# A conditioned adapter on one core: down_beta's load moves to another DMA queue

**Profiler page.** One profiled execution on the slowest core, in us unless ns is written; L12 is line 12 of the kernel. 1 busy time (PEld: TensorE's weight loads), 2 busy tenths in 40 slices (PEclk: granted clock), 3 DMA queues, 4 the chain that ended last, 5 costly groups with the idle time before them and its releaser, 6 DMA issues. The chain is left out here.

```text
span 41.5 us, 1112 instructions
## 1 busy us (share of the span) xinstructions
PE 35.1 (85%) x377; PEld 24.4 (59%) x377; DVE 28.1 (68%) x51; ACT 27.7 (67%) x72; POOL 30.3 (73%) x38
## 2 busy tenths in 40 slices
PE   0999968999999999999999999999999955993000
PEld 0997646675777665748755865566698421680000
DVE  2000330654691969988889997799999899999300
ACT  0195414137889969997997599798699779970000
POOL 3200060748299999999999999898999999999000
PEclk9999999999999999999999999999999999999999
DMA  0196999999999998100660700920840570396891
GB/s 0 43 278 148 280 312 328 333 391 339 403 399 395 410 399 304 63 24 18 235 253 14 255 0 8 410 95 0 332 182 0 237 284 0 150 377 239 306 391 61
DMA packets 4406, 9.02 MB, mean 217 GB/s; under 512 B 1008, under 2 KB 1456, under 8 KB 4400
## 3 DMA queue, kind: packets, MB, share of 16 engines
q1 hardware_dynamic: 3872, 8.49, 54.9%
q10 hardware_dynamic: 528, 0.46, 3.6%
HBM read 4.75 MB, written 4.19 MB: 215 GB/s over the span
## 5 line engine op out<-in xcount | busy, mean ns | idle before, releaser
L171 POOL TENSOR_TENSOR out_sb<-out_sb,ub_part 128x512 f32<-128x512 f32 x14 | 17.7, 1280 | 0.3
L263 ACT ACTIVATE ub_part<-ub,act_sum 128x256 f32<-128x256 f32 x29 | 13.1, 497 | 0.1
L373 DVE TENSOR_TENSOR up_ps<-up_ps,ug 128x512 f32<-128x512 f32 x14 | 9.5, 697 | 2.3 <-ACT act_sum L253 2.1
L237 ACT ACTIVATE xT<-xT_ps 128x512 f32<-128x512 f32 (+1 forms) x11 | 8.6, 784 | 3.0 <-PE xT_ps L487 2.8
L187 POOL TENSOR_TENSOR chunk_sum<-xT 128x256 f32<-128x256 f32 (+1 forms) x6 | 5.5, 914 | 6.2 <-ACT xT L237 6.1
L504 PE MATMUL down_ps<-xT,dp_sb 128*64 128x128 f32 (+1 forms) x88 | 9.3, 331 | 0.5 <-DMA dp_sb<-in_L_cond_down_project 0.5
L383 DVE SCALAR_TENSOR_TENSOR out_sb<-x_sb,up_ps 128x512 f32<-128x512 f32 x14 | 9.4, 681 | 0.3
L541 PE MATMUL up_ps<-up_sb,act 64*128 64x257 f32 x56 | 8.9, 414 | 0.0
L164 POOL TENSOR_TENSOR down_sum<-scaled 128x128 f32<-128x128 f32 (+1 forms) x11 | 6.4, 584 | 0.8 <-DVE scaled L352 0.6
L487 PEld LDWEIGHTS xT_ps<-ident,x_sb 64*128 64x128 f32 x128 | 5.6, 143 | 1.8 <-issue 1.1
L504 PEld LDWEIGHTS down_ps<-xT,dp_sb 128*64 128x64 f32 x88 | 5.0, 136 | 2.6 <-DVE scaled L352 0.7
(11 more groups left out here) (41 smaller groups left out, 18.7 us busy)
## 6 DMA issues: line engine op xcount, KB each, us to landing
x_sb<-in_x SPq DMA_DIRECT2D x5, 512.0 KB, 7.3
out<-out_sb SPq DMA_DIRECT2D x4, 512.0 KB, 2.8
out<-out_sb SPq DMA_DIRECT2D x7, 256.0 KB, 2.0
x_sb<-in_x SPq DMA_DIRECT2D x6, 256.0 KB, 4.5
out<-out_sb ACTq DMA_DIRECT2D x1, 256.0 KB, 2.3
up_sb<-in_L_cond_up_project ACTq DMA_DIRECT2D x2, 64.0 KB, 3.7
up_cond<-in_L_cond_up_gamma SPq DMA_DIRECT2D x1, 128.0 KB, 4.2
up_cond<-in_L_cond_up_beta SPq DMA_DIRECT2D x1, 128.0 KB, 4.0
```

Of the source, the lines that this page charges most:

```text
L171: nc.gpsimd.tensor_tensor(out_sb[:, tiles, :], out_sb[:, tiles, :], ub_part[:, BY_POOL.index(n) % UB_SLOTS], ALU.add).then_inc(out_ready, 1)
L237: nc.scalar.activation(xT[:, g % 2, 0:2 * cols].rearrange("d (m r p) -> d r m p", r=2, p=HALF), xT_ps[:, :, 0:cols].rearrange("d r (m p) - ...
L263: nc.scalar.activation(ub_part[:, i % UB_SLOTS, j, :], ub[:, :], ACT.Copy, scale=act_sum[:, n, j:j + 1]).then_inc(ub_part_ready, 1)
L373: nc.vector.tensor_tensor(scaled_to, block_ps, ug[:, :].unsqueeze(1).to_broadcast([P, 2, D]), ALU.mult).then_inc(ug_part_ready, 1)
```

**Starting point.**

| | before |
|---|---|
| time, median of 3 runs | 45.06 us (43.3, 45.14, 45.06) |
| the profiled execution's own time | 43.39 us |
| its span, first to last instruction | 41.5 us |
| PE / PEld busy | 35.1 us / 24.4 us |
| DVE / ACT / POOL busy | 28.1 / 27.7 / 30.3 us |
| granted TensorE clock | 1.00 of full speed throughout |
| moved by DMA | 9.02 MB |

**Reference program.**

```python
dg = conditions @ down_gamma      # 64 x 64
db = conditions @ down_beta       # 64 x 64
ug = conditions @ up_gamma        # 64 x 256
ub = conditions @ up_beta         # 64 x 256
w_down = down_project[None, :, :] * dg[:, None, :] + db[:, None, :]
act = relu(einsum('bsd,bdh->bsh', x, w_down))
w_up = up_project[None, :, :] * ug[:, None, :] + ub[:, None, :]
out = x + (einsum('bsh,bhd->bsd', act, w_up) + x)
```

**Change tried.** down_beta is no longer issued by SyncE's queue between x group 0 and down_project, but by ScalarE's queue, behind down_gamma. In SyncE's queue, down_project and all that stands behind it move up by one place.

```diff
@@ block.sync
                 if g == 0:
-                    sp.dma_start(down_cond[:, 1, :], down_beta).then_inc(down_cond_in, 16)
                     sp.dma_start(dp_sb[:, :, :], down_project.rearrange("(c p) h -> p c h", p=P)).then_inc(dp_in, 16)
@@ block.scalar
             act_e.dma_start(cond_sb[:, :], cond).then_inc(cond_in, 16)
             act_e.dma_start(down_cond[:, 0, :], down_gamma).then_inc(down_cond_in, 16)
+            act_e.dma_start(down_cond[:, 1, :], down_beta).then_inc(down_cond_in, 16)
             act_e.wait_ge(ones_ready, 1)
```

**Forecast.** The prediction took arrivals and TensorE's fixed order as the bound; one 0.42 us issue less ahead of down_project would bring 0 to 0.3 us, 0.25 likely, to the end: 45.06 - 0.25 = 44.8 us, range 43.1 to 45.3.

**After the run.** Change in run time: +4.3%.

The changed kernel took 46.78 us (median of 6 runs, 45.22 to 47.16) against 44.14 us for the kernel before (median of 6, 43.3 to 45.14). It is slower: the ratio is 1.0432, with a 95% interval of 1.0371 to 1.0492. The times of either kernel fall into two groups about 1.6 us apart (before: 43.3 to 43.6 and 44.7 to 45.1; after: 45.2 to 45.4 and 46.7 to 47.2): lower against lower or upper against upper, after is 1.9 us longer; the ratio compares the lower groups, and the trace of after comes from its upper group, that of before from its lower one.

A forecast was written before the change was run, and what follows sets the result against it.

The forecast's parts named there:

- The step that failed: the flight of down_beta: ScalarE's queue: issued at 1.91 us behind down_gamma, down_beta lands at 4.5 to 4.6, just ahead of products starting at 4.66.
- strongest counter-case: Coefficient products: down_beta flies 3.9 us, lands at 5.8, costs net 0.6 us, giving 45.7; slower by over 2%: chance 0.08.
- The gain that was forecast, 0.25 us: First down product gains about 0.2 us, transposes of x group 1 about 0.25; 0 to 0.3 in sum, 0.25 likely.
- down_project did come early: SyncE's queue: down_project starts about 0.45 us earlier and, its flight unchanged, is there at about 5.1 us.
- waited for ScalarE's copy of xT: First down product: its next bound is the first copy of xT, ending at 5.35 us.
- still waited 0.27 us for x: Transposes of x group 1: they follow about 0.25 us earlier, and x no longer holds them (wait before: 0.35 us).
- The step that held, with the other sign: From 20 us on: GpSimd (4.00 of 4.00 us) and VectorE (3.79) carry an early gain to the end, unless a wait eats it.
- The spread of the times: Times of before lie at 43.3 and 45.1 us; a median at the lower would read as faster whatever the change does.

**Why the prediction was wrong.**

The prediction was 44.8 us, no change that matters; the change made the kernel slower by 4.3% (ratio 1.0432, 1.9 us), with a median of 46.78 us against 44.14.

**The main cause.** down_beta, moved to ScalarE's queue, landed at about 6.8 us instead of 3.7 (it flew 4.8 us from 1.96 us, not 2.5 from 1.16), and TensorE stood still for 2.10 us at the coefficient products, which its written order puts ahead of the first down product. The coefficient products moved behind the transposes of x group 1, with every load as the change has it, brought the kernel back to a ratio of 1.0002 (0.996 to 1.0045). The reverse holds too: with the loads of before and those products merely waiting for a load that lands at 7.0 us, the ratio was 1.0549, and the last VectorE operation started at 41.84 us, as in the changed kernel (41.83).

**The step that failed: the flight of down_beta.** The prediction took its flight from the two loads as they were placed before, 2.5 to 2.7 us, and put its landing at 4.5 to 4.6 us, just ahead of its use. The flight took 4.8 us. In its old place the load had only x group 0 ahead of it in its queue; in its new one it was issued at 1.96 us, after down_project and x group 1 and in the company of up_gamma. With x group 1 and all that follows held back until down_beta was there, the flight was 2.6 us again from the same place of the same queue, and ScalarE's queue moved 332 packets from 3 to 4 us instead of 170. The Trainium skill, "DMA: Bandwidth & Descriptors", section "Queues, rings and completion order", says that every DMA engine takes turns, packet by packet, between the queues that have work for it. The traces agree as far as they show this: from 3 to 4 us both queues moved packets (265 of SyncE's, 170 of ScalarE's) in the changed kernel, and ScalarE's moved 332 when x group 1 and what follows it were held back.

**The way it could go wrong was named, and priced too low.** The prediction gave as its strongest counter-case that down_beta would fly 3.9 us beside more traffic, land at 5.8 and cost 0.6 us net, with a chance of 0.08 for slower. The mechanism was right. The flight was 0.9 us longer than that, so that the stand-still reached 2.10 us, and the bound of 3.9 us had been read from a load that was issued ahead of x group 1, not behind it.

**The term that was missing: TensorE's pace.** Every trace starts at a low pace and changes to a high one: a 64x64 product of the transposes takes 0.31 us ahead of the change and 0.22 us behind it, the matrix multiplies for ug 0.71 us each at the low pace and 0.43 at the high one. The clock records of the traces begin with a rise to full clock at just that time: at 4.65 us in the kernel before, at 13.03 us in the changed one. The prediction had no term for this, and the two traces differ by it as well as by the change: the delay grew from 2.2 us at the coefficient products to 3.76 us at the first up products. With six products without use put into the gap, the loss shrank to a ratio of 1.0246; in that trace the clock rose at 4.28 us, the products for ug ran at the high pace, and the end came only 1.27 us late. With no late load, but without the warm-up products (the six that TensorE multiplies before any data is there), the clock rose at 11.39 us and the end was 2.06 us late. So of the 3.76 us between the traces, 1.27 are the late coefficients at the high pace and the other 2.49 come with the low pace; counted in the other order, 2.06 are the low pace alone and 1.70 the late coefficients on top of it.

What the change costs by like times is 1.9 us (45.3 against 43.4 us, and 46.9 against 45.0), more than 1.27; the medians lie 2.6 us apart, as four of six runs of the changed kernel took the longer time and three of six of before. The changed kernel's runs near 45.3 us have no trace, so what the other 0.6 us are stays open. Whether the stand-still puts off the clock's rise is not shown either: the low pace was there before it, and the clock rose as late as 10.28 and 13.65 us in two kernels that had the warm-up and no stand-still ahead of the coefficient products. The Trainium skill, "TensorE: Matmul & The Clock Gate", section "What's actually happening", says that TensorE is throttled by default and that activity lifts this. The traces agree that the pace starts low and rises once TensorE has worked.

**The gain that was forecast, 0.25 us, was not there.** down_project did come early, at 4.1 us instead of 5.5 (the prediction said 5.1; its flight was a microsecond shorter too). But the down product then waited for ScalarE's copy of xT, as the prediction said, and with the coefficient products moved back, so that nothing waited for down_beta, it started at 5.52 instead of 5.56 us. The transposes of x group 1 started at 6.20 instead of 6.32 and still waited 0.27 us for x, which the prediction had ruled out: issued 0.46 us earlier, x flew 4.5 us instead of 4.2. With down_beta left out altogether the times were 43.43 to 45.09 us beside 43.22 to 45.01 for the kernel before: no gain was seen.

**The step that held, with the other sign.** The prediction said that what is won or lost early is carried to the end, since GpSimd and VectorE are full from 20 us on. A delay of 3.76 us at 13.45 us was 3.76 us at the last VectorE operation.

**The spread of the times.** The prediction saw 43.3 and 45.1 us among the three times of before and only widened its range for the gap. The kernel before without its warm-up products gave 45.03 to 45.8 us four times out of four, and the one of them with a trace ran at the low pace up to 11.39 us; so the times of 44.7 to 45.1 us of the kernel before fit runs in which the clock rises late. No run of the unchanged kernel at such a time has a trace. One of the kernel without down_beta does: 45.09 us, with the rise at 10.28 us in spite of the warm-up.

**What to carry to other kernels.**

Don't carry a load's flight time over from one queue and place to another: ask what is already issued on both queues when it starts, and when the earliest engine that runs in a fixed order meets its wait. Where several small loads feed one early step, put work that doesn't need them ahead of that step in the engine's order; here that made a 4.6 us flight free. Price a stand-still by what reaches the end, which was not its length here: with the coefficient products 2.1 us late, 1.3 us arrived at the high pace. And before the difference of two traces is read as the price of a change, compare the lengths of equal products in both: here about half of the 3.76 us was not the change's.

**What the runs showed of the hardware that was not expected.**

- The low pace does not show in the granted clock that the profile gives for a stretch. The row of after for 8 to 12 us gives 1.00, the level of 2.4 GHz, while its products took 0.71 us instead of 0.43:

```profile
8.00:12.00 4.00, 4.00 (x31) 2.60 (x27) 0.89 (x3) 0.73 (x2) 1.18 (x2) 1.00 1.00 392
```

  The first clock record of that trace is the rise at 13.03 us; the profile gives 1.00 for what lies ahead of it, where there is no record. So the 1.00 "throughout" in the table of before holds only from 4.65 us on. That the stretch ahead of the rise is the lower level, 1.2 GHz, is read from the lengths of equal products: in all eight traces a 64x64 product takes 0.31 us ahead of the recorded rise and 0.22 us behind it. The Trainium skill, "TensorE: Matmul & The Clock Gate", section "Seeing it yourself", warns that recorded clock events are not always reliable; here the recorded rises agree with the measured lengths.
- The recorded rise of the clock came up to 9 us later in one of these kernels than in another, and a late rise did not need a stand-still:

| kernel | clock's rise, us | TensorE's wait for a load at the coefficient products |
|---|---|---|
| changed, gap filled with six products | 4.28 | 0.66 us, behind the six |
| changed, coefficient products later | 4.59 | none |
| before | 4.65 | none |
| changed, down_beta left out | 10.28 | none |
| before, no warm-up | 11.39 | none |
| before, products wait for a later load | 12.89 | 2.20 us |
| changed | 13.03 | 2.10 us |
| changed, x group 1 held back | 13.65 | none |

  These are single executions. Warm-up and a closed gap may raise the odds of an early rise, and four runs of each are few. They don't settle it.
- Six products without use, 1.60 us of TensorE's time, took 2.3 us off the changed kernel's median (44.52 against 46.78 us) and 0.8 us off its two fastest runs (45.22 and 45.37).
